# Delta-rule layers: the inversion's steps spread anew over VectorE's stages, and q's exponentials on ScalarE straight from the scores

### Which function is being tuned?

```python
def delta_rule(q, k, v, beta):
    def step(W, inp):
        qt, kt, vt, bt = inp
        wk = jnp.einsum('bhde,bhe->bhd', W, kt)
        v_new = bt * (vt - wk)
        W = W + jnp.einsum('bhd,bhe->bhde', v_new, kt)
        out = jnp.einsum('bhde,bhe->bhd', W, qt)
        return (W, out)
...
def fast_ff(x, ln_g, ln_b, slow_w, out_w):
    h = layer_norm(x, ln_g, ln_b)
    qkvb = jnp.einsum('sbi,oi->sbo', h, slow_w).reshape(slen, bsz, H, 3 * D + 1)
    q, k, v, beta = jnp.split(qkvb, [D, 2 * D, 3 * D], axis=-1)
    q = jax.nn.softmax(q, axis=-1)
    k = jax.nn.softmax(k, axis=-1)
    beta = jax.nn.sigmoid(beta)
    attn = delta_rule(q, k, v, beta)
    ...
```

### Which lines change?

ScalarE takes q's exponentials directly from the scores in PSUM, one head of 64 columns at a time, with the negated maximum of that head as the bias; VectorE's `shift("q", u)` is gone, and its maximum of q is written negated. The 16 exponentials of a stage stand on ACT in four groups of four. PE's two waits on `shift_q` become waits on `exp_q`. On VectorE `SPLIT` goes from 17 to 8, so that nine steps of the inversion move from the end of a stage into the next, and both the steps and the sums of q are spread anew between the other work; the masks of the q-k products and the addition of the projected output now stand ahead of `begin`, and `turn_blocks` behind it.

```diff
-        SPLIT = 17
+        SPLIT = 8
...
-                turn("kb", 1, kb[1], TURN_KB[1], "kb", "shift_q", c + 1)
+                turn("kb", 1, kb[1], TURN_KB[1], "kb", "exp_q", c + 1)
...
-                turn("q", 0, q_rows[0], TURN_Q[0], "rows_q", "shift_q", c + 2)
+                turn("q", 0, q_rows[0], TURN_Q[0], "rows_q", "exp_q", c + 2)
...
+                def exp_from_scores(u, start, stop):
+                    if prepares:
+                        act.wait_ge(s["top_q"], c + u + 1)
+                        scores = heads(bank[0:C, PROJ_Q[u], :])
+                        for h in range(start, stop):
+                            ins = act.activation(q_rows[u][0:C, h, :], scores[:, h, :], ACT.Exp,
+                                                 bias=top["q"][u][:, h, :])
+                        if stop == NH:
+                            ins.then_inc(s["exp_q"], 1)
...
-                exp("q", 0, q_rows[0])
                 solved(0, 0)
-                exp("q", 1, q_rows[1])
+                exp_from_scores(0, 0, NH // 2)
                 turned("kb", 0, TURN_KB[0], kb_t[par][0])
                 turned("k", 0, TURN_K[0], k_t[0])
+                exp_from_scores(0, NH // 2, NH)
                 solved(0, 1)
                 turned("k", 1, TURN_K[1], k_t[1])
...
+                exp_from_scores(1, 0, NH // 2)
                 turned("kb", 1, TURN_KB[1], kb_t[par][1])
+                exp_from_scores(1, NH // 2, NH)
...
-                        dve.tensor_reduce(top[n][u][:, :, :], heads(bank[0:C, bank_of[n][u], :]), AX, ALU.max)\
+                        dve.tensor_reduce(top[n][u][:, :, :], heads(bank[0:C, bank_of[n][u], :]), AX, ALU.max,
+                                          negate=n == "q")\
...
+                go_on(SPLIT, SPLIT + 1)
...
-                shift("q", 0)
...
-                shift("q", 1)
-                go_on(SPLIT, SPLIT + 2)
+                go_on(SPLIT + 1, SPLIT + 4)
                 rest(0)
+                go_on(SPLIT + 4, SPLIT + 6)
                 sums("q", 0)
                 inverse_sums("q", 0)
-                sums("q", 1)
-                inverse_sums("q", 1)
-                go_on(SPLIT + 2, SPLIT + 5)
+                go_on(SPLIT + 6, SPLIT + 8)
...
-                go_on(SPLIT + 5, SPLIT + 9)
+                go_on(SPLIT + 8, SPLIT + 10)
+                sums("q", 1)
+                inverse_sums("q", 1)
+                go_on(SPLIT + 10, SPLIT + 13)
                 rest(1)
-                go_on(SPLIT + 9, BLOCK - 1)
+                go_on(SPLIT + 13, SPLIT + 17)
                 right_hand_side(0)
+                go_on(SPLIT + 17, BLOCK - 1)
                 right_hand_side(1)
-                begin(0, 4)
...
                 mask_qk(0)
-                begin(4, 6)
                 mask_qk(1)
-                begin(6, 8)
+                begin(0, SPLIT)
                 turn_blocks()
-                begin(8, SPLIT)
```

More of the change, by code:

```diff
@@ L1379, in fast_weights @@
         s = {n: sem(n) for n in (
-            "copied", "proj_k", "proj_q", "proj_v", "proj_beta", "top_k", "top_q", "shift_k", "shift_q",
+            "copied", "proj_k", "proj_q", "proj_v", "proj_beta", "top_k", "top_q", "shift_k",
             "exp_k", "exp_q", "total_k", "total_q", "recip_k", "recip_q", "rows_k", "rows_q",
```

### What does the profiler show before the change?

One profiled execution on the slowest core, in us unless ns is written; L12 is line 12 of the kernel. 1 busy time (PEld: TensorE's weight loads), 2 busy tenths in 40 slices (PEclk: granted clock), 3 DMA queues, 4 the chain that ended last, 5 costly groups with the idle time before them and its releaser, 6 DMA issues. The chain is left out here.

```text
span 3248.1 us, 46612 instructions
## 1 busy us (share of the span) xinstructions
PE 2452.8 (76%) x16426; PEld 1423.2 (44%) x16426; DVE 2078.8 (64%) x4507; ACT 1209.8 (37%) x1954; POOL 649.3 (20%) x632
## 2 busy tenths in 40 slices
PE   6657777777679999667778777776677777876598
PEld 2232222222244444245556555633455565655343
DVE  2348898898657777367777777412777777773332
ACT  4455445454422222433333333244333333332332
POOL 0004555555300000122122222002222122120000
PEclk9878888888879999777888777788787788776699
DMA  0000000000100000012222122100212222111000
GB/s 32 9 0 1 1 1 1 0 0 1 39 1 0 0 0 1 23 30 40 41 40 37 25 39 41 30 13 10 36 25 40 40 41 40 30 31 30 15 0 26
DMA packets 280797, 65.84 MB, mean 20 GB/s; under 512 B 272968, under 2 KB 274464, under 8 KB 280224
## 3 DMA queue, kind: packets, MB, share of 16 engines
q1 hardware_dynamic: 280608, 63.09, 10.4%
HBM read 44.20 MB, written 18.86 MB: 19 GB/s over the span
## 5 line engine op out<-in xcount | busy, mean ns | idle before, releaser
L1515 PE MATMUL fw_p<-fw_w,fw_xs 128*127 128x512 f32 (+1 forms) x512 | 325.5, 763 | 232.9 <-DVE fw_qk L1915 203.7
L907 POOL TENSOR_TENSOR ma_hc<-ma_state,ma_c 128x508 f32<-128x508 f32 x256 | 302.4, 1184 | 361.3 <-DVE ma_state L994 273.1
L1931 DVE TENSOR_TENSOR fw_lane_p<-fw_lane_a,fw_lane_x 128x126 f32<-128x126 f32 (+22 forms) x992 | 276.8, 279 | 151.0 <-DMA fw_lane_a<-fw_a_dram 124.4
L994 DVE TENSOR_TENSOR_SCAN ma_state<-ma_da,ma_ps_dbx 128x510 f32<-128x510 f32 x256 | 311.5, 1217 | 32.6 <-issue 24.1
L1935 DVE TENSOR_TENSOR fw_lane_x<-fw_lane_x,fw_lane_p 128x126 f32<-128x126 f32 (+22 forms) x992 | 296.6, 299 | 34.1
L809 PE MATMUL ma_ps_y<-ma_hc,const 128*128 128x508 f32 x480 | 256.0, 660 | 8.3 <-POOL ma_hc L907 8.3
L1515 PEld LDWEIGHTS fw_p<-fw_w,fw_xs 128*127 128x127 f32 x512 | 119.2, 279 | 312.7 <-issue 306.6
L1748 ACT ACTIVATE fw_k_rows<-fw_k_rows 127x512 f32<-127x512 f32 x64 | 40.3, 629 | 470.3 <-DVE fw_k_rows L1868 469.6
L989 DVE TENSOR_TENSOR ma_ps_dbx<-ma_ps_b,ma_dtx 128x508 f32<-128x508 f32 x256 | 172.6, 674 | 32.2 <-PE ma_ps_b L793 28.3
L1094 ACT ACTIVATE ex_sig<-ex_gate,ex_gate_scaled 128x508 f32<-128x508 f32 x128 | 87.6, 684 | 264.5 <-PE ex_gate L1064 264.5
L886 ACT ACTIVATE ma_da<-ma_dt,ma_a 128x508 f32<-128x508 f32 x256 | 168.6, 708 | 39.2 <-DVE ma_dt L946 39.1
(11 more groups left out here) (289 smaller groups left out, 4903.4 us busy)
## 6 DMA issues: line engine op xcount, KB each, us to landing
fw_lane_a<-fw_a_dram SPq DMA_DIRECT2D x64, 256.0 KB, 4.3
fw_a_dram<-fw_a_t SPq DMA_DIRECT2D x128, 64.0 KB, 2.1
fw_x_dram<-fw_lane_x SPq DMA_DIRECT2D x64, 128.0 KB, 3.0
fw_x_rows<-fw_x_dram SPq DMA_DIRECT2D x128, 64.0 KB, 3.2
fw_x_t<-fw_x_dram SPq DMA_DIRECT2D x128, 64.0 KB, 2.7
x_in<-in_x SPq DMA_DIRECT2D x4, 512.0 KB
ex_gate_up<-in_gate_up SPq DMA_DIRECT2D x1, 2048.0 KB
out<-h SPq DMA_DIRECT2D x1, 2032.0 KB, 6.2
```

What stands on the lines that cost most here:

```text
L907: pool.tensor_tensor(two(hc[m % 8][:, :]), state[m % 4][:, :, 1:L + 1], two(c_kept[n % 2][:, :]), ALU.mult).then_inc(s["hc"], 1)
L994: dve.tensor_tensor_scan(line(state[m % 4][:, :, :]), line(da[h][n % 4][:, :, :]), line(dbx[h]), 0.0, ALU.mult, ALU.add).then_inc(s["scan" ...
L1515: pe.matmul(bank[0:C, bk, u * NH:u * NH + n] if name == "beta" else bank[0:C, bk, 0:n], xs[:, u * C:(u + 1) * C], w[:, at:at + n], start=T ...
L1931: dve.tensor_tensor(p, lane_a[:, j:j + 1, j + 1:BLOCK].to_broadcast(shape), lane_x[:, 0:shape[1], j:j + 1].to_broadcast(shape), ALU.mult)\
```

### What were the times without the change?

| | |
|---|---|
| time, median of 3 runs | 3251.18 us (3248.86 to 3253.37) |
| the profiled execution | 3249.85 us, its span 3248.1 us |
| PE busy | 2452.8 us, 76% |
| DVE busy | 2078.8 us, 64% |
| ACT busy | 1209.8 us, 37% |
| POOL busy | 649.3 us, 20% |
| lane products, DVE L1931 | 992 x, 276.8 us, idle before them 151.0 us, of it 124.4 us on the DMA of `lane_a` |
| lane subtractions, DVE L1935 | 992 x, 296.6 us |
| turns of x, DVE L1909 | 32 x (16 in each layer), from 1436.1 to 2974.2 us |

### What was predicted before the run?

A circle of waits (DVE's work, trip through DRAM, DVE's work) bounds the stage: 42.75 us instead of 44.5, 28 x 1.75 = 49; 3249.85 - 49 + 4.4 at the ends = 3205 us, range 3150 to 3250.

### What happened to the run time?

Change in run time: -1.1%.

The changed kernel takes 3218.37 us in the median of 3 runs (3213.38 to 3218.5) where the kernel before took 3251.18. The ratio is 0.9892, with a 95% interval of 0.9877 to 0.9907: 0.9 to 1.2% faster. The forecast was 3205. The profiled execution took 3218.5, its span 3216.7, against 3249.85 and 3248.1 before.

A forecast was written before the change was run, and what follows sets the result against it.

The forecast's parts named there:

- the same sheet: The forecast's timeline of DVE through a changed stage, from the maximum of k: last step at 30.3 us, stage 42.75.
- Masks and addition: On DVE, moved ahead of `begin`: they run while `lane_a` travels and leave the circle, worth 1.5 us a stage.
- the circle: Closed loop setting the stage: DVE's work to the last inversion step, the trip through DRAM, DVE's work to k's next maximum.
- Steps 8 to 16: Inversion steps on DVE, 5.8 us, moved ahead of the trip: they pay only where they fill waits for PE.
- The two shifts: DVE's shifts of q, gone in the change: counted as 2 x 0.61 us out of the circle.
- Exponentials: On ACT, 0.30 us each, 0.21 apart; they make PE's chain 1.3 us late at kb's turn, `rest(1)` 2.1 us late.
- ACT as the bound: Rival: exponentials 0.384 us apart lengthen the path, stage 44.85 us, time 3264 us, slower; chance 0.10.
- PE's chain: PE's work from `below_blocks` on starts 0.25 us late, since the next projection ends just after x is turned.
- Both clock rivals: TensorE's clock rises early: stage 40.35 us, time 3138, chance 0.18; or late: stage 44.25, time 3247, chance 0.09.
- the term of 6.6 us: The trip through DRAM, from SP's start to step 0 on DVE, taken as 6.6 us.
- the forecast's 0.9: Steps 0 to 7 on DVE stretch by 0.9 us under POOL's masks.
- stage 16: End of each layer: ten steps instead of five follow `rest(1)`, and nothing hides them; 2.9 us lost.

The follow-up runs named there:

- masks alone: The kernel before with only the addition and both masks moved ahead of the inversion's eight first steps: 3235.11 us, ratio 0.9935.
- the wide exponentials' kernel: The change with q's softmax as before (shift on DVE, one exponential of 512 columns for each chunk): 3191.81 us, ratio 0.9809 to the kernel before.
- the steps put back: The change with inversion steps 8 to 16 behind the turn of x as before (SPLIT 17): 3278.38 us, ratio 1.0069 to the kernel before.
- the early groups: The change with chunk 0's eight exponentials ahead of `solved(0,0)` and chunk 1's eight ahead of the copy of kb: 3186.27 us, ratio 0.9803 to the kernel before.
- the busy kernel: The change with three useless matmuls ahead of the projection of k and three ahead of `below_blocks`: 3169.01 us, ratio 0.9765 to the kernel before.

### Why was the prediction right, and where its size was off?

**The mechanism held, with the change's parts of either sign.** Read as a ladder of ratios: masks alone 0.9935; with the moved steps 0.9809 (the wide exponentials' kernel); with the narrow exponentials 0.9892. Of 3251 us that is -21, -41 and +27. The steps of such a ladder depend on their order. The expectations, from the same sheet, had -42 for the masks and +36 for the exponentials: one gain half as large, one loss three quarters as large. These two misses have opposite signs; that the sum came as close as it did is in part luck.

**Masks and addition: right only beside the moved steps.** The 1.5 us do leave the circle, but "that gives nothing by itself" was said of PE's wait alone; the runs showed that moving PE's gap also has a price, 0.9 us of late clock in the mean of the trace.

**Steps 8 to 16: right.** They pay where they fill waits for PE, 1.8% by the steps put back. The two shifts, by contrast, were counted as a gain of 1.2 us; by the early groups against the wide exponentials they lie in a wait and bring nothing.

**Exponentials: size right, sign of the whole edit not given.** They take 0.317 us in the median, and four stand within 0.90 to 0.92 us, so 0.20 apart; the forecast had 0.30 and 0.21. All of them, then one group and what waits for it on ACT and PE:

```profile
L1755 ACT ACTIVATE fw_q_rows<-fw_p,fw_top_q x512: 296/317/378, 1379.0 to 2883.0; 127x64 f32<-127x64 f32 x171
```

```profile
2618.25 0.92 ACT L1755 ACTIVATE fw_q_rows<-fw_p,fw_top_q 127x64 f32<-127x64 f32 x4
```

```profile
2619.30 0.65 PE L1526 MATMUL fw_p<-const,fw_kb 128*128 128x128 f32 x4 [0.94 <-ACT fw_q_rows L1755]
...
2628.81 1.11 PE L1616 MATMUL fw_p<-fw_u_new,fw_a_t 64*64 64x64 f32 x16 [0.91 <-ACT fw_u_new L1788]
```

PE's two waits are those foretold: `turn("kb", 1)` waits for the second group, and `join_rest(1)` (L1616) for `solved(1,0)`. The sheet had the shifts as a gain and the late chain as a cost without setting one against the other; the sum of them is a loss of 27 us. ACT as the bound fell with these rows: the rival needed 0.34 apart. The estimate of 0.24 us by the Trainium skill ("ScalarE: Activation LUTs", section "What ACT_TABLE_LOAD costs") was a little too much for this case, and nothing else hangs on it.

**PE's chain: mis-sized, the chain term of the sheet.** The sheet had it 0.25 us late. Over 26 looped stages of the trace `rest(0)` starts at t = 10.9 to 12.9, mean 12.1, where the sheet had 11.35; moved steps and the wait for `carried` absorb most of it, and the last step ends at 30.5 in the mean (30.3 foretold). In the stage shown `corner_blocks` starts at 4.03 instead of 3.46, and the work from there to `rest(0)` takes 0.6 us longer at the lower clock. The granted clock is 0.51 over the stage's first 10 us; before it was 0.57:

```profile
2724.43:2734.43 10.00, 7.67 (x93) 4.77 (x92) 8.45 (x21) 5.29 (x10) 4.09 (x4) 0.57 0.01 2
```

Both clock rivals had a part of the truth: the clock is a little later, and were it early the stage would be near what the busy kernel shows (41.1 us; the rival had 40.35). What PE did ahead of the stage shown:

```profile
2599.39 4.02 PE L1515 MATMUL fw_p<-fw_w,fw_xs 128*127 128x512 f32 x8 [2.98 <-POOL fw_xs L1479]
2606.31 1.92 PE L1571 MATMUL fw_p<-fw_x_turned,fw_a_t 32*32 32x32 f32 x64 [2.90 <-issue]
```

These are the two waits foretold, for `xs` and for the turned x. With useless matmuls in both places, and nothing else changed, the clock is full where it was 0.51, although a gap of 3.81 us is left ahead of the first of them. So which of the two comes is decided by PE's gaps.

The Trainium skill's page "TensorE: Matmul & The Clock Gate" (section "HAM oscillation — how this bites in real kernels") has gaps between bursts bring the clock down in each round; this trace agrees (0.51 behind gaps of 2.98 and 2.90 us, 1.00 in the busy kernel).

**The trip: mis-sized, the term of 6.6 us.** From SP's start to step 0 it takes 7.0 us in the mean over 26 looped stages, in turns about 6.5 and 7.5. SP's queue in the stage shown (7.09 from the first row to step 0), beside the earlier trace rows:

```profile
2636.81 1.38 SPq L1425 DMA_DIRECT2D fw_x_dram<-fw_lane_x  x2
2638.23 1.32 SPq L1430 DMA_DIRECT2D fw_lane_a<-fw_a_dram  x2
2640.50 2.28 SPq L1438 DMA_DIRECT2D fw_x_rows<-fw_x_dram  x4
```

Before, by the same count, it was 6.8, and there too in turns (6.4 and 7.2), so the trip did not get shorter: the 6.44 us of stage 1 was no better than the short ones of the loop. (Counted from the end of the last step it fell from 7.3 to 7.0: before, SP started up to 1.7 us after that end in the first layer, and now at once.) What grew is the write: from SP's start of `x_dram` to that of `x_rows` it takes 3.6 and 5.4 us in turns in the change (3.69 in the stage shown), before 3.6 in every looped stage of the first layer and 4.2 in the mean in the second. But the write doesn't explain the trip: in the first layer the long write goes with the long trip, in the second the long write with the short one. In the first layer POOL's masks stretch step 0 in every stage, and more where the trip is long; in the second they do so only where it is short. The 0.85 us of stretch in the mean is the forecast's 0.9.

**The sum.** The last step 0.2 later, the trip 0.4 longer, the stretch, SP's start and what follows 0.3 less: 43.05 us a stage instead of 42.75, 28 x 0.3 = 8 of the 13 us by which the forecast was short. By the turns, stage 16 lost 3.2 and 2.8 us (2.9 foretold for each); the layers' starts gained 0.9 together where 1.4 was foretold. About 4 us lie outside the two layers, where the change touches nothing, 3.0 of them ahead of the first; these were not followed up.

### What carries over to other kernels?

Find the circle of waits that sets the period, and price an edit by what it takes out of the circle; then look where the idle time of TensorE goes, since a gap that moves to just ahead of awaited matmuls can eat the gain through the clock. An added instruction on a third engine costs by what is queued behind it: the same sixteen exponentials cost 27 us or nothing, by their place in ScalarE's list. A release that is taken away uncovers the next one, and what then starts sooner can meet another engine's work, so ask for both before buying the release off with a buffer.

### What did the runs show of the hardware?

Useless matmuls made the kernel faster, 1.3% in the change and 1.6% with the masks alone, and did nothing at another place. A lane operation of DVE that meets POOL's masks stretches from 0.19 to 1.2 us, and with POOL's masks earlier it does not (0.19 in each of 26 stages). The same write to DRAM takes about 3.6 and 5.4 us in turns from stage to stage, and the trip 6.5 and 7.5, not always the long with the long; why they alternate, and why the write did not in the first layer before, is open.
